# Gated linear attention: two batch rows side by side in the last two products, the bias on GpSimd, the far levels copied by ScalarE

**Profiler page.** The page is one execution under the profiler, slowest core; times in us unless marked ns, Lnnn a source line. Parts: engine busy times, 40 slices in busy tenths (PEclk is TensorE's granted clock), DMA queues, the critical chain, the costliest instruction groups (busy, mean ns, idle before and its releaser), DMA issues. The chain is left out here.

```text
span 1705.8 us, 73728 instructions
## 1 busy us (share of the span) xinstructions
PE 1577.3 (92%) x27840; PEld 1262.0 (74%) x27840; DVE 1357.0 (80%) x2918; ACT 1227.1 (72%) x2753; POOL 841.5 (49%) x1742
## 2 busy tenths in 40 slices
PE   6999999997999999999999999999999957899997
PEld 5888888885677777777777777777777745778886
DVE  5999999993798888888888888888888876555553
ACT  3666666663888888888888888888888863566664
POOL 4666666661455555555555555555555544111111
PEclk9999999997999999999999999999999987899999
DMA  4540000000011111101111011110111024121221
GB/s 145 163 137 0 0 0 0 0 0 20 20 34 32 37 37 37 35 27 37 37 37 37 25 37 37 37 37 25 37 37 42 31 71 148 52 83 61 85 82 63
DMA packets 71422, 79.47 MB, mean 47 GB/s; under 512 B 8033, under 2 KB 61602, under 8 KB 71330
## 3 DMA queue, kind: packets, MB, share of 16 engines
q1 hardware_dynamic: 69794, 74.05, 14.2%
q0 software_dynamic: 1536, 4.10, 0.7%
HBM read 42.34 MB, written 35.92 MB: 46 GB/s over the span
## 5 line engine op out<-in xcount | busy, mean ns | idle before, releaser
L1054 DVE TENSOR_REDUCE a_nmax<-a_psM 128x8 bf16<-128x1024 f32 x256 | 311.9, 1218 | 105.0 <-PE a_psM L1219 103.7
L877 POOL TENSOR_TENSOR a_parts<-a_parts 128x512 f32<-128x512 f32 x128 | 162.4, 1269 | 240.6 <-ACT a_parts L991 240.6
L981 ACT ACTIVATE a_pT<-a_psE 128x1024 f32<-128x1024 f32 x256 | 252.3, 1060 | 6.8 <-PE a_psE L1248 6.8
L991 ACT ACTIVATE a_parts<-a_psO,a_half_rows 128x256 f32<-128x256 f32 x512 | 202.3, 494 | 71.2 <-DVE a_oT L1070 71.2
L1061 DVE RECIPROCAL a_rden<-a_parts 128x256 f32<-128x256 f32 x128 | 223.5, 1746 | 14.1 <-POOL a_parts L877 10.5
L1272 PE MATMUL a_psA<-a_w_o,a_oT 128*128 128x256 f32 x512 | 144.7, 405 | 29.2 <-DVE x_rows L1076 26.6
L341 DVE TENSOR_TENSOR g_X<-g_X,g_fac 128x256 f32<-128x256 f32 (+1 forms) x384 | 153.7, 400 | 0.8
L1240 PE MATMUL a_psE<-lent_q,a_kT 32*128 32x256 f32 x2048 | 147.1, 400 | 4.3 <-issue 0.9
L1262 PE MATMUL a_psO<-a_pT,a_v 128*32 128x128 f32 x4096 | 139.2, 277 | 7.5 <-ACT a_pT L981 5.6
L1272 PEld LDWEIGHTS a_psA<-a_w_o,a_oT 128*128 128x128 f32 x512 | 87.2, 190 | 65.3 <-issue 47.2
L1204 PE MATMUL a_psE<-lent_w,a_cT 128*128 128x256 f32 x512 | 130.2, 398 | 1.6
(11 more groups left out here) (227 smaller groups left out, 3691.6 us busy)
## 6 DMA issues: line engine op xcount, KB each, us to landing
x_rows<-in_x SPq DMA_DIRECT2D x64, 256.0 KB, 2.9
a_cT<-in_ctx_turned SPq DMA_DIRECT2D x64, 256.0 KB, 2.7
out_x<-x_rows SPq DMA_DIRECT2D x16, 1024.0 KB, 4.9
x_early<-x_rows SPq DMA_DIRECT2D x48, 260.0 KB, 3.0
x_late<-x_rows SPq DMA_DIRECT2D x16, 260.0 KB, 3.4
f_w<-in_L_ffn_w SPq DMA_DIRECT2D x2, 1024.0 KB, 11.3
f_work<-scratch_idx SPq DMA_DIRECT2D x1, 512.0 KB, 6.1
lent_w<-in_L_xattn_Wq SPq DMA_DIRECT2D x1, 256.0 KB, 3.2
```

Source lines behind the costliest of these rows:

```text
L877: eng.tensor_tensor(parts[:, 0], parts[:, 0], parts[:, 1], ALU.add).then_inc(joined, 1)
L981: eng.activation(pT[:, r, 2 * pair:2 * pair + 2], psE[:, 2 * pair:2 * pair + 2].rearrange("p q (k t) -> p q k t", k=4), ACT.Exp).then_inc( ...
L991: last = eng.activation(parts[:, odd, what], psO[:, odd * 2 * P:(odd + 1) * 2 * P], ACT.Copy, scale=half_rows[:, half:half + 1])
L1054: eng.tensor_reduce(out, psM[:].rearrange("p q (k s) -> p q k s", k=4), AX.X, ALU.max, negate=True).then_inc(nmax_done, 1)
```

**Old kernel.**

| | before |
|---|---|
| time, median of 3 (lowest to highest) | 1707.56 us (1705.5 to 1716.0) |
| profiled execution: its time / its span | 1707.64 us / 1705.8 us |
| busy over the span: PE, DVE, ACT, POOL | 1577.3, 1357.0, 1227.1, 841.5 us |
| stretch 110 to 220 us (inside the attention stage), busy: PE, DVE, ACT, POOL | 109.45, 102.20, 71.50, 73.17 us |
| granted TensorE clock in that stretch | 1.00 |

**Reference program.**

```python
q = h @ Wq + bq;  k = sigmoid(h @ Wk + bk);  g = sigmoid(h @ Wg + bg);  v = h @ Wv + bv
def step(state, inp):
    q_t, k_t, g_t, v_t = inp
    state = state * g_t[:, :, None] + k_t[:, :, None] * v_t[:, None, :]
    return state, einsum('bkv,bk->bv', state, q_t)
out = scan(step) @ Wo + bo
x = x + out
```

**Modification.**

`weighted` writes the two rows' results to different partition halves of PSUM instead of side by side in the free dimension; `project_out` reads them from there, each with its own copy of `Wo` in the same partition half, into two PSUM banks. The bias leaves `Wo`: GpSimd adds it to the unit's rows of x once the normalization has read them, and the residual addition waits for that. VectorE masks only the near levels (192 of 320 columns per row); ScalarE copies the far ones out of PSUM unmasked, after the mask and before the gates. The parts of `psL` that no product writes hold the zeros of the first memset. Declarations of the new semaphores are left out.

```diff
@@ -97,10 +97,11 @@
 
         w_qkg = sb("g_w_qkg", [P, 3, DC, KV])
         w_v = sb("g_w_v", [P, DC, KV])
-        w_o = sb("g_w_o", [KV + 1, D])
+        w_o = sb("g_w_o", [P, D])
+        b_o = sb("g_b_o", [P, D])
         b_qkg = sb("g_b_qkg", [P, 3])
         b_v = sb("g_b_v", [P, 2, KV])
-        level_mask = sb("g_level_mask", [P, NEAR_W + P])
+        level_mask = sb("g_level_mask", [P, NEAR_W])
         mhalf = sb("g_mhalf", [P, 2])
 
         stats = sb("g_stats", [P, 2, 6])
@@ -120,14 +121,14 @@
         AL = sb("g_AL", [P, 2, 2, NEAR_W + P])
         near = sb("g_near", [P, 2, 2, 32])
         v = sb("g_v", [P, 2, 2, KV])
-        oT = sb("g_oT", [KV + 1, 2, 2, P])
+        oT = sb("g_oT", [P, 2, P])
 
         psT = ps("g_psT", [P, 512])
         psP = ps("g_psP", [P, 512])
         psV = ps("g_psV", [P, 512])
         psL = ps("g_psL", [P, 2, 512])
         psO = ps("g_psO", [P, 512])
-        psW = ps("g_psW", [P, 512])
+        psW = ps("g_psW", [P, 2, 512])
 
         x_dma = [sem("g_x_even"), sem("g_x_odd")]
         w_dma = sem("g_w_dma")
@@ -171,13 +174,14 @@
                 (w_qkg[:, 2], hbm["L0_attn_Wg"]), (w_v[:], hbm["L0_attn_Wv"]),
             ):
                 sp.dma_start(dst, src.rearrange("(c p) n -> p c n", p=P)).then_inc(w_dma, 16)
-            sp.dma_start(w_o[0:KV, :], hbm["L0_attn_Wo"]).then_inc(w_dma, 16)
-            sp.dma_start(w_o[KV:KV + 1, :], hbm["L0_attn_bo"].rearrange("(a n) -> a n", a=1)).then_inc(w_dma, 16)
+            for r in range(2):
+                sp.dma_start(w_o[r * KV:(r + 1) * KV, :], hbm["L0_attn_Wo"]).then_inc(w_dma, 16)
+            sp.dma_start(b_o[:], hbm["L0_attn_bo"].partition_broadcast(P)).then_inc(w_dma, 16)
             sp.dma_start(b_qkg[:], hbm["attn_bias_cols"]).then_inc(w_dma, 16)
             for r in range(2):
                 sp.dma_start(b_v[:, r, :], hbm["L0_attn_bv"].partition_broadcast(P)).then_inc(w_dma, 16)
             sp.dma_start(level_mask[:], hbm["level_mask"]).then_inc(w_dma, 16)
-        NW = 10 * 16
+        NW = 11 * 16
 
         block = ctx.enter_context(nc.Block())
 
@@ -235,11 +239,21 @@
                         eng.wait_ge(product_done, u * 5 + k + 1)
                         E = E2
 
+            def bias_of(u):
+
+                eng.wait_ge(hn_done, u + 1)
+                rows = x_all[:, bass.ds(u * 2, 2), :]
+                eng.tensor_tensor(rows, rows, b_o[:].unsqueeze(1).broadcast_to([P, 2, D]), ALU.add).then_inc(bo_done, 1)
+
             def body(i, parity, on):
+                if isinstance(i, int) and i == 0:
+                    eng.wait_ge(w_dma, NW)
                 if on(2):
                     rstd_of(i + 2, parity)
                 if on(1):
                     blocks_of(i + 1, 1 - parity)
+                if on(0):
+                    bias_of(i)
             run_skewed(eng, units, LEAD, TAIL, body, DRAIN)
 
         @block.scalar
@@ -268,9 +282,16 @@
                 need(eng, X_done, u - 1)
                 eng.activation(X[:, parity, 3 * P:4 * P], psP[:, 0:P], ACT.Identity, bias=b_qkg[:, 0:1]).then_inc(q_done, 1)
 
+            def place_far(u, parity):
+
+                eng.wait_ge(masked_done, u + 1)
+                need(eng, O_ps, u - 1)
+                eng.activation(AL[:, parity, :, NEAR_W:NEAR_W + P], psL[:, :, NEAR_W:NEAR_W + P], ACT.Copy).then_inc(far_done, 1)
+
             def place_near(u, parity):
 
                 eng.wait_ge(near_done, u + 1)
+                eng.wait_ge(far_done, u + 1)
                 for j in range(4):
                     block = slice(32 * j, 32 * j + 32)
                     at = NEAR_W + 32 * j
@@ -285,7 +306,7 @@
             def outputs_of(u, parity):
                 eng.wait_ge(O_ps, u + 1)
                 need(eng, W_ps, u - 1)
-                eng.activation(oT[0:KV, parity], psO[0:KV, 0:2 * P].rearrange("p (b t) -> p b t", b=2), ACT.Copy).then_inc(oT_done, 1)
+                eng.activation(oT[:, parity], psO[:, 0:P], ACT.Copy).then_inc(oT_done, 1)
 
             def body(i, parity, on):
                 other = 1 - parity
@@ -299,6 +320,8 @@
                     hT_of(i + 2, parity)
                 if on(-1):
                     outputs_of(i - 1, other)
+                if on(0):
+                    place_far(i, parity)
                 if isinstance(i, int) and i == -2:
                     eng.wait_ge(w_dma, NW)
                 if on(2):
@@ -311,8 +334,7 @@
                 last = eng.memset(fac[h][:], 1.0)
                 if h in (8, 32):
                     last.then_inc(setup_v, 1)
-            eng.memset(psL[:], 0.0)
-            eng.memset(oT[KV:KV + 1], 1.0).then_inc(setup_v, 1)
+            eng.memset(psL[:], 0.0).then_inc(setup_v, 1)
 
             def v_of(u, parity):
                 eng.wait_ge(v_ps, u + 1)
@@ -359,9 +381,8 @@
             def mask_of(u, parity):
 
                 eng.wait_ge(L_ps, u + 1)
-                need(eng, O_ps, u - 1)
-                eng.tensor_tensor(AL[:, parity], psL[:, :, 0:NEAR_W + P],
-                                  level_mask[:].unsqueeze(1).broadcast_to([P, 2, NEAR_W + P]), ALU.mult).then_inc(masked_done, 1)
+                eng.tensor_tensor(AL[:, parity, :, 0:NEAR_W], psL[:, :, 0:NEAR_W],
+                                  level_mask[:].unsqueeze(1).broadcast_to([P, 2, NEAR_W]), ALU.mult).then_inc(masked_done, 1)
 
             def near_of(u, parity):
                 eng.wait_ge(masked_done, u + 1)
@@ -371,7 +392,8 @@
 
             def residual_of(u):
                 eng.wait_ge(W_ps, u + 1)
-                eng.tensor_tensor(x_all[:, bass.ds(u * 2, 2), :], psW[:].rearrange("p (b d) -> p b d", b=2),
+                eng.wait_ge(bo_done, u + 1)
+                eng.tensor_tensor(x_all[:, bass.ds(u * 2, 2), :], psW[:, :, 0:D],
                                   x_all[:, bass.ds(u * 2, 2), :], ALU.add).then_inc(x1_done, 1)
 
             def body(i, parity, on):
@@ -441,6 +463,7 @@
             def levels(u, parity):
                 eng.wait_ge(X_done, u + 1)
                 need(eng, masked_done, u)
+                need(eng, far_done, u)
                 settle(eng, pe_tally)
                 factors = lambda h: 4 * P + h * 2 * P
 
@@ -466,14 +489,14 @@
                 eng.wait_ge(v_done, u + 1)
                 need(eng, oT_done, u)
                 for r in range(2):
-                    last = eng.matmul(psO[0:KV, r * P:(r + 1) * P], v[:, parity, r, :], AL[:, parity, r, NEAR_W:NEAR_W + P], start=True, stop=True)
+                    last = eng.matmul(psO[r * KV:(r + 1) * KV, 0:P], v[:, parity, r, :], AL[:, parity, r, NEAR_W:NEAR_W + P], start=True, stop=True)
                 last.then_inc(O_ps, 1)
 
             def project_out(u, parity):
                 eng.wait_ge(oT_done, u + 1)
                 need(eng, x1_done, u)
                 for r in range(2):
-                    last = eng.matmul(psW[:, r * D:(r + 1) * D], oT[:, parity, r, :], w_o[:], start=True, stop=True)
+                    last = eng.matmul(psW[:, r, 0:D], oT[r * KV:(r + 1) * KV, parity, :], w_o[r * KV:(r + 1) * KV, :], start=True, stop=True)
                 last.then_inc(W_ps, 1)
 
             def body(i, parity, on):
@@ -1997,7 +2020,7 @@
         split[((i[:, None] ^ i[None, :]) >> k) > 0] = 1 << k
     before = i[:, None] < i[None, :]
     near = [((split == h) & before)[:32, :32] for h in (16, 8, 4, 2, 1)] + [np.eye(32, dtype=bool)]
-    level_mask = np.concatenate([np.tile(m, (4, 1)) for m in near] + [(split >= 32) & before], 1).astype(np.float32)
+    level_mask = np.concatenate([np.tile(m, (4, 1)) for m in near], 1).astype(np.float32)
     tiles = rows // ROWS_PER_TILE
     row_base = ((np.arange(tiles)[None, :] * ROWS_PER_TILE + i[:, None] // SLOTS) * P).astype(np.float32)
     late = np.where(np.arange(tiles) >= tiles - LATE_TILES, (tiles - LATE_TILES) * ROWS_PER_TILE * P, 0).astype(np.float32)[None, :]
```

More of the change, by code:

```diff
@@ L144, in gla_phase @@
         masked_done = sem("g_masked_done")
+        far_done = sem("g_far_done")
         near_done = sem("g_near_done")
@@ L165, in gla_phase @@
         x1_done = sem("g_x1_done")
+        bo_done = sem("g_bo_done")
         def load_consts(sp):
```

**Predicted.** The prediction took a dependency round of 5.87 us in the attention stage, from normalization to the gates' end, as the bound; 64 units x 0.1 us = 6 us saved gave 1701 us, range 1682 to 1718.

**After the run.** The kernel now needs 1.0% more time.

| | before | after |
|---|---|---|
| time, median | 1707.56 us (1705.5 to 1716.0) | 1727.66 us (1724.82 to 1733.13) |
| ratio to before, 95% interval | | 1.0105 [1.0083, 1.0128] |
| span of the profiled execution | 1705.8 us | 1731.1 us |

A forecast was written before the change was run, and what follows sets the result against it.

The forecast's parts named there:

- it fits: Attention stage, GpSimd: the added bias addition of 1.27 us fits into its 1.71 us wait a unit, with 0.44 us left.
- The scales come 0.6 us later, still ahead of the gates' end: Attention stage: with the bias on GpSimd, the normalization's scales come some 0.6 us later, still before ScalarE's gates end.
- The named rival: Attention stage: GpSimd's work stretches beside VectorE, 5.4 us a unit lengthened to 6.05, giving 1723 us; slower by over 1%: 0.18.
- The gain: Attention stage: 0.1 us a unit, an estimate, from the weighted product inside the round; 64 x 0.1 = 6 us.
- the output projection's saving: Outside the round, after the projections: up to half of 0.73 us weight loading saved, but TensorE then waits for the normalization.
- the far copy fits: Attention stage, ScalarE: the far copy should fit into the 1.01 us that ScalarE waits before the gates.

**Why the prediction was wrong.**

The forecast was 1701 us, likely no change; measured were 1727.66 us, 1.05% slower. The main cause is the bias addition that the change gave to GpSimd: a VectorE product stands still while it runs, 0.93 us a unit. With the addition left out, and all else of the change kept, the kernel took 1689.5 us, 1.0% less than before; put alone into the old kernel it made that 1735.3 us, 1.4% more. In the changed kernel it costs about 36 us, against some 18 us that the rest of the change gains.

**The step that failed: "it fits".** The prediction priced the addition at 1.27 us of GpSimd's time and set it against the 1.71 us a unit that GpSimd waited. Its size was right, 1.27 us. But it set the addition against GpSimd's time alone and put its price on VectorE at nothing. GpSimd's addition reads two operands from on-chip memory, and VectorE's level product, which does the same, stood still while it ran: started at 189.00 beside an addition that ended at 190.18, the product ended at 190.46, 1.46 us instead of about 0.41. In all 64 units the product that met the addition ended 0.28 to 0.29 us after it, whether it had started 0.07 us or 1.09 us into it. A residual addition with one operand in PSUM, moved beside the bias addition in another run, took its usual 0.67 us. Over a unit the stall is 0.93 us more for VectorE, which had been busy 93% of the stage and had only just been given back 0.27 us by the smaller mask (544 instead of 817 ns). VectorE ended at 98% busy and, from 120 to 250 us, waited for no other engine. The Trainium skill, SBUF — State Buffer, section Who interferes with whom, describes an exclusive lock on a port pair that VectorE and GpSimd share. The trace agrees, with the ends at 0.28 to 0.29 us and the undisturbed residual.

The kernel before already held a sign of it, the other way round, that the prediction did not read:

```profile
186.92 0.41 DVE L341 TENSOR_TENSOR g_X<-g_X,g_fac 128x256 f32<-128x256 f32 x1
186.94 0.56 POOL L233 TENSOR_SCALAR g_fac<-g_X 128x128 f32<-128x128 f32 x1
```

GpSimd's instruction, which reads one operand from on-chip memory, starts just after VectorE's level product and ends 0.17 us after it. Such meetings were in 29 of the 64 units, and the instruction then took 0.49 to 0.58 us; in the other 35 it took 0.30 to 0.31 us.

**That it is not the length.** With a fill of 1.38 us in place of the addition, which writes but reads nothing, the level products kept their 0.40 us and the kernel took 1706.0 us. So of the roughly 36 us about 20 go with the stall and about 16 with such a stretch of GpSimd's time where VectorE is not held up (by the intervals, each give or take some 10). The traces of the attention stage alone say the same: 356.7 us without the bias, 373.7 with the fill, 394.3 with the addition. In the changed kernel VectorE set the pace and GpSimd still waited 0.69 us a unit for its means, so how the two prices share there was not separated. An addition that reads only one operand from on-chip memory was not tried.

**"The scales come 0.6 us later, still ahead of the gates' end": the slack was used up.** The stalled product stands ahead of the means in VectorE's order, the means feed GpSimd's scales, and the scales feed the normalization. Before, from 120 to 250 us, the scales lay ready 0.56 or 1.13 to 1.17 us before the normalization started, in turn from unit to unit; after, it starts 0.14 to 0.15 us behind them in every unit. In one round they came at 186.44 us, 0.09 us after the gates' end; the normalization started at 186.59 us, having waited 0.25 us for them, and the transposes waited 0.79 us. In the next round they came at 192.32 us, still ahead of the gates' end at 192.55.

**The named rival had about the right time and the wrong engine.** It let GpSimd's work stretch beside VectorE by an eighth, an assumed size, for 1723 us. The bias addition did not stretch, at 1.27 us; VectorE was the one held up. That its time came within 5 us is luck.

**The gain was mis-sized.** The prediction took 0.1 us a unit, 6 us, for the two products. Without the bias the kernel was 18 us below the old one, and its attention stage 12 us (356.7 instead of 368.7), 0.19 us a unit. From the start of the projections to the start of the gates it is 1.66 us instead of 1.88: the weighted products no longer run on into the projections. The claim that the output projection's saving would come back as a wait of the transposes was borne out in part: weight loading there fell from 0.73 to 0.30 us, and the transposes, which had started at once, then waited 0.17 to 0.29 us for the normalization. The gain was not split further between the products, the smaller mask and the far copy.

**Where the far copy fits.** Without the bias it took 0.38 us within ScalarE's wait for the projections, and 0.21 to 0.71 us of that wait was left ahead of the gates. In the changed kernel the mask, behind the stalled product, came late: the copy waited 0.99 us for it, and the gates, which stand behind the copy, followed without a wait. No run put the copy behind the gates, so its share in the loss stays open.

**What to carry to other kernels.**

Before work is moved to an idle GpSimd, look at which VectorE instructions will run beside it: here an f32 addition with both operands in on-chip memory stopped a VectorE product of the same kind for as long as it ran, while a fill and VectorE operations with at most one such operand were not disturbed. Where VectorE is nearly full, price the addition on VectorE as well as on GpSimd, and trace which result stands behind the held-up instruction. An engine's waiting time is room only if its next result is not already on a closed round: a fill of 1.4 us that held up no VectorE product still cost some 16 us here.

**What the runs showed of the hardware that was not expected.**

The stall is all or nothing: level products that began 0.07 to 1.09 us into an addition all ended 0.28 to 0.29 us after its end, in each of 64 units. It also goes the other way: in the kernel before, a GpSimd instruction of 0.31 us took up to 0.58 us when it started inside a VectorE product of two operands in on-chip memory. Eight GpSimd instructions on 128x2 elements kept it busy 1.65 us in all, more than one addition of 128x512 (1.27 us); each took 0.19 to 0.20 us where no such product was running at its start, and up to 0.44 us where one was. In one kernel, with the residual moved beside the bias addition, the granted TensorE clock from 120 to 250 us was 0.93 in the mean in place of 1.00, so part of that time ran at 1.2 GHz in place of 2.4. In one round there, the levels took 1.63 us instead of 1.35 and the projections 2.38 instead of 1.48, behind a wait of 0.78 us; the changed kernel kept 1.00 with waits of 0.79 us, so the wait alone does not explain it.
